# Key projections of the next pass in quarters, spread over the end of the second cross attention and the coupled network

**Profile.** The page is one execution under the profiler, slowest core; times in us unless marked ns, Lnnn a source line. Parts: engine busy times, 40 slices in busy tenths (PEclk is TensorE's granted clock), DMA queues, the critical chain, the costliest instruction groups (busy, mean ns, idle before and its releaser), DMA issues.

```text
span 1115.5 us, 19646 instructions
## 1 busy us (share of the span) xinstructions
PE 1031.1 (92%) x7176; PEld 676.5 (61%) x7184; DVE 798.7 (72%) x1880; ACT 636.3 (57%) x1728; POOL 311.6 (28%) x666
## 2 busy tenths in 40 slices
PE   9999899999899999999889999999889998898886
PEld 4577457855566655775547745775455665577463
DVE  3684886668697588648788588666869758864777
ACT  2582655385586357459468355647647724644833
POOL 1274102341065301142118420224105730224110
PEclk9999999999999999999999999999999999999999
DMA  9340000000010000000000000000000000000000
GB/s 342 87 150 1 20 10 1 1 1 2 1 39 1 20 2 9 1 1 1 1 20 20 1 20 1 10 1 1 1 1 20 2 1 1 1 1 1 2 1 20
DMA packets 16431, 22.78 MB, mean 20 GB/s; under 512 B 2256, under 2 KB 14032, under 8 KB 16208
## 3 DMA queue, kind: packets, MB, share of 16 engines
q1 hardware_dynamic: 15472, 20.85, 5.7%
q10 hardware_dynamic: 864, 0.68, 0.2%
HBM read 19.42 MB, written 2.10 MB: 19 GB/s over the span
## 4 chain that ended last, share of the span: by engine, by line
PE 52%; DVE 27%; ACT 11%; issue 6%; POOL 3%; DMA 1%; ACTq 0%; DVEq 0%; POOLq 0%
PE PS L534 8%; PE PS L941 4%; PE PS L706 4%; ACT work L1400 3%; PE PS L692 3%; PE PS L655 3%; ACT work L1626 3%; PE PS L910 2%; DVE stat L1764 2%; PE PS L565 2%; PE PS L672 2%; PE PS L801 2%; DVE maxx L1970 2%; PE PS L509 2%; DVE work L1975 2%
## 5 line engine op out<-in xcount | busy, mean ns | idle before, releaser
L2363 POOL TENSOR_TENSOR rstd<-var,minus_half 128x2 f32<-128x2 f32 x64 | 45.8, 716 | 528.1 <-DVE var L1777 528.1
L1626 ACT ACTIVATE work<-PS,nmax 120x256 f32<-120x256 f32 x256 | 118.5, 487 | 18.3 <-DVE nmax L2201 17.6
L2201 DVE TENSOR_REDUCE nmax<-PS 120x2 f32<-120x512 f32 x128 | 82.4, 686 | 36.0 <-PE PS L941 35.9
L1400 ACT ACTIVATE work<-PS,nmax 128x256 f32<-128x256 f32 x176 | 81.7, 487 | 16.3 <-DVE nmax L1837 16.1
L1837 DVE TENSOR_REDUCE nmax<-PS 128x2 f32<-128x512 f32 x128 | 82.4, 679 | 10.6 <-PE PS L655 10.6
L2377 POOL TENSOR_SCALAR work<-work,inv 128x256 f32<-128x256 f32 x176 | 81.6, 483 | 0.0
L2358 POOL TENSOR_TENSOR pool_pause<-minus_half 128x1 f32<-128x1 f32 x96 | 28.6, 298 | 179.3 <-DVE inv L1844 91.2
L655 PE MATMUL PS<-work 64*128 64x256 f32 x512 | 70.0, 397 | 5.9 <-ACT work L1400 5.6
L1353 ACT COPY turned_a<-PS 128x512 f32<-128x512 f32 x24 | 14.2, 590 | 99.7 <-PE PS L509 99.7
L655 PEld LDWEIGHTS PS<-work 64*128 64x128 f32 x512 | 44.6, 186 | 26.8 <-ACT work L1400 14.7
L706 PE MATMUL PS<-wo,work 128*128 128x256 f32 x256 | 58.5, 384 | 0.0
(11 more groups left out here) (276 smaller groups left out, 2536.3 us busy)
## 6 DMA issues: line engine op xcount, KB each, us to landing
xa<-in_x_dram SPq DMA_DIRECT2D x4, 512.0 KB, 4.0
out_dram<-x_room SPq DMA_DIRECT2D x7, 256.0 KB, 2.2
rows<-in_rows_dram SPq DMA_DIRECT2D x1, 1536.0 KB, 10.9
turned_x<-in_x_turned_dram SPq DMA_DIRECT2D x3, 512.0 KB, 3.6
late<-in_L_attn_W_dram SPq DMA_DIRECT2D x2, 768.0 KB, 8.3
wq<-in_attn_q_dram SPq DMA_DIRECT2D x1, 1024.0 KB, 9.8
wk<-in_attn_k_dram SPq DMA_DIRECT2D x1, 1024.0 KB, 11.8
late<-in_ffn_gate_dram SPq DMA_DIRECT2D x1, 1024.0 KB, 13.9
```

Source lines behind the costliest of these rows:

```text
L1400: op = act.activation(e0[u % 3][:, st, hh, :], bank(2 * (u % 2) + hh)[:, st * S:(st + 1) * S], ACT.Exp, bias=nmax0[:, u % 2, hh, st:st + 1 ...
L1626: op = act.activation(e1[:, par, r, kv, :], bank(SCORE_1[r])[0:M, kv * S:(kv + 1) * S], ACT.Exp, bias=nmax1[:, par, r, kv:kv + 1], accum_o ...
L2201: dve.tensor_reduce(nmax1[:, par, r, :], bank(SCORE_1[r])[0:M, :].rearrange("p (v s) -> p v s", v=2), AX.X, ALU.max, negate=True).then_inc ...
```

**Timings so far.**

| what | before |
|---|---|
| median of three runs | 1117.15 us |
| profiled execution, its own time | 1117.21 us |
| its span | 1115.5 us |
| mean granted TensorE clock | 0.995 |
| TensorE matmul busy | 1031.1 us, 92% |
| VectorE busy | 798.7 us, 72% |
| ScalarE busy | 636.3 us, 57% |
| chain that ended last, by engine | PE 52%, DVE 27%, ACT 11%, issue 6%, POOL 3% |

**Computes.**

```python
def _L0_attn_ref(x, kernel, WO):          # x: 8 x 256 x 256, 16 heads of 64
    q = einsum('bsm,hmd->bhsd', x, kernel[0])
    k = einsum('bsm,hmd->bhsd', x, kernel[1])      # the key projections
    v = einsum('bsm,hmd->bhsd', x, kernel[2])
    attn = softmax(einsum('bhsd,bhtd->bhst', q, k) * scale)
    ...
def _L1_ffn_ref(x, ...):                  # the coupled network
    gf = _global_net(x.mean(axis=1, keepdims=True), ...)     # 3 layers
    out = x
    for _ in range(3):
        tf = _coupling_net(out, ...)      # 4 layers: gelu, gelu, gelu, sigmoid
        combined = 0.7 * gf + 0.3 * tf
        coupling = 0.1 + adaptive_range * (combined - 0.5) * 2.0
        out = out + coupling * _twist(out)
    return out
```

**Change tried.** A key projection can now be issued in four quarters: one sequence (256 columns) and one weight block each. `keys0` takes quarters, and `keys0_whole` keeps the form with 512 columns, one weight block at a time. The second half of key 1 moves from the middle of the score loop of the second cross attention to behind it, with its copy on ScalarE. Key 2 uses the 512-column form in the same place. The first quarter of key 3 goes ahead of the last turn of the cross attention, the other three stay behind it. Key 4, which stood whole at the start of the coupled network, is dealt out over four places in its first part, and its copy moves behind `global_3(1)`. Key 5 stays. Key 6, two halves before, becomes four quarters, two of them earlier. Key 7 is computed in quarters in its old places.

```diff
-            def keys0(it, j, halves=(0, 1)):
+            def keys0(it, j, quarters=(0, 1, 2, 3)):
-                if 0 in halves:
+                if 0 in quarters:
...
-                for k in halves:
-                    mm = pe.matmul(bank(KEY_FILL[j]), wk0[:, k, j * P:(j + 1) * P], turned_x[:, k, :],
-                                   start=(k == 0), stop=(k == KD - 1))
-                if 1 in halves:
+                for b in range(NB):
+                    for k in range(KD):
+                        if KD * b + k in quarters:
+                            mm = pe.matmul(bank(KEY_FILL[j])[:, b * S:(b + 1) * S], wk0[:, k, j * P:(j + 1) * P],
+                                           turned_x[:, k, b * S:(b + 1) * S], start=(k == 0), stop=(k == KD - 1))
+                if 3 in quarters:
+                    mm.then_inc(k0_done.sem, 1)
+
+            def keys0_whole(it, j, half):
+
+                if half == 0:
+                    pe.wait_ge((q0_kept if j == 0 else k0_kept).sem, q0_kept.at(it, J) if j == 0 else k0_kept.at(it, j))
+                mm = pe.matmul(bank(KEY_FILL[j]), wk0[:, half, j * P:(j + 1) * P], turned_x[:, half, :],
+                               start=(half == 0), stop=(half == KD - 1))
+                if half == KD - 1:
                     mm.then_inc(k0_done.sem, 1)
...
                 turn_c0(0)
                 if then is not None:
-                    keys0(then, 4)
+                    keys0(then, 4, (0,))
...
                 net_2(it, 0, 0)
                 global_net_2(it, 0)
+                if then is not None:
+                    keys0(then, 4, (1,))
                 turn_c0(1)
...
                 net_1(it, 1)
                 global_net_1(it, 1, then)
+                if then is not None:
+                    keys0(then, 4, (2,))
                 net_2(it, 0, 1)
                 net_1_crossed(it, 1)
                 global_net_2(it, 1)
                 net_3(it, 0, 1)
                 global_net_3(it, 1)
+                if then is not None:
+                    keys0(then, 4, (3,))
                 net_2(it, 1, 0)
...
                 net_2(it, 1, 1)
+                if then is not None:
+                    keys0(then, 6, (0,))
                 net_3(it, 1, 1)
+                if then is not None:
+                    keys0(then, 6, (1,))
                 net_2(it, 2, 0)
                 net_4(it, 1, 1)
                 net_3(it, 2, 0)
                 if then is not None:
-                    keys0(then, 6, (0,))
+                    keys0(then, 6, (2,))
                 else:
                     spin(1)
                 net_4(it, 2, 0)
                 if then is not None:
-                    keys0(then, 6, (1,))
+                    keys0(then, 6, (3,))
...
-                    if then is not None and n in (12, 16, 20, 24):
-                        keys0(then, (n - 12) // 8, (1 - n // 4 % 2,))
+                    if then is not None and n in (12, 16, 20):
+                        keys0_whole(then, (n - 12) // 8, 1 - n // 4 % 2)
...
+                else:
+                    keys0_whole(then, 1, 1)
                 weigh_1(it, 2 * GX - 1)
                 turn_back(it, 1)
                 if then is not None:
-                    keys0(then, 2)
+                    keys0_whole(then, 2, 0)
+                    keys0_whole(then, 2, 1)
+                    keys0(then, 3, (0,))
                 else:
                     spin(4)
                 turn_normed(it, "z0", aff, 1)
                 if then is not None:
-                    keys0(then, 3)
+                    keys0(then, 3, (1, 2, 3))
...
-                    if then is not None and n in (18, 26):
-                        keep_k0(then, (n - 18) // 8)
+                    if then is not None and n == 18:
+                        keep_k0(then, 0)
                     if n == 25:
                         keep(it, "z0", 0)
+                if then is not None:
+                    keep_k0(then, 1)
                 load_table(ACT.Gelu)
...
                 keep_c0(0)
-                if then is not None:
-                    keep_k0(then, 4)
                 gelu_1(0, 0)
...
                 global_3(1)
+                if then is not None:
+                    keep_k0(then, 4)
                 gelu_2(1, 0)
```

More of the change, by code:

```diff
@@ L1053, in coupled_ffn @@
                 if then is not None:
-                    keys0(then, 5, (0,))
+                    keys0_whole(then, 5, 0)
                 else:
@@ L1058, in coupled_ffn @@
                 if then is not None:
-                    keys0(then, 5, (1,))
+                    keys0_whole(then, 5, 1)
                 else:
@@ L1114, in attn0 @@
                 else:
-                    keys0(it, J - 1, (0,))
+                    keys0(it, J - 1, (0, 1))
                     scores0(it, 1, last)
-                    keys0(it, J - 1, (1,))
+                    keys0(it, J - 1, (2, 3))
                     turn_final(last, 1)
```

**Estimate beforehand.** No engine is full; a chain of short TensorE, ScalarE and VectorE steps releasing each other sets the time. 0.48 + 0.43 + 0.5 - 0.1 = 1.3 us a pass, 3.9 us in three, gives 1113.2 us, between 1110.8 and 1115.8.

**After the run.** The kernel needs nearly the same time, 0.41% less.

The changed kernel takes 1112.89 us (median of six runs, 1111.14 to 1114.24), the kernel before 1117.12 us in the same six rounds: a ratio of 0.9959, with a 95% interval of 0.9949 to 0.9969. That is 4.2 us less. The profiled execution of the changed kernel took 1113.01 us.

The account below looks back on a forecast made before the run.

Parts of the forecast that it names:

- The copy of key 1: End of the second cross attention: ScalarE's copy, moved behind the last exponential, saves 0.48 us a pass.
- A quarter of key 3 ahead of the turn: Between last turn and output projection: a quarter moved ahead, where TensorE waits for VectorE's norm, saves 0.43 us a pass.
- A quarter instead of a half of key 6 before the fourth layer of the last cycle: Last cycle of the coupled network: the half ended 0.5 us after the layer's input was ready; 0.5 us less a pass.
- Key 4 dealt out over four places: Start of the coupled network: key 4 holds only sequence 0 back, the chain runs through sequence 1's norm; counted as nothing.
- A loss of 0.1 us a pass where the quarters are tight: New quarters, about 0.47 us each, mostly fit into waits; perhaps 0.1 us a pass lost where one is tighter.
- the third term: Key 6 before the fourth layer of the coupled network's last cycle: a quarter there instead of a half, 0.5 us less.
- The rival: Half-clock stretches on the coupled network's matmuls in every pass, about 2 us each, eat the gain: 1119 us.

**Why the prediction came out right.**

The kernel went from 1117.12 to 1112.89 us, ratio 0.9959 (0.9949 to 0.9969), and 1113.2 us had been forecast, between 1110.8 and 1115.8 us. The cause is three small pieces of work for the next pass (the copy of its key projection 1, a quarter of projection 3, a quarter of projection 6) that stood on the chain of waits and now stand in waits of their engine, in each of three passes. VectorE, whose program is the same in both kernels, shows it: how much earlier its instructions start in the changed kernel, its lead, grows by 0.49, 0.41 and 0.43 us at exactly three places of a pass, 1.33 us a pass, 4.0 us in three. Elsewhere it moves by a few hundredths at a time, other than at the clock's half-speed stretches and at the start (last point). Each of the three moves, made alone, shows its own step and no other.

- The copy of key 1: forecast 0.48 us less a pass, because ScalarE's 0.48 us copy stood between the exponentials at the end of the second cross attention. Right: with the copy alone moved the kernel took 1115.05 us against 1116.91 us, with steps of 0.49 to 0.51 us. Moving the half of key 1's matmuls that feeds it added no gain (0.48 to 0.50 us a pass with both): it went from a place where TensorE had slack (its wait for VectorE grew from 0.18 to 1.24 us) into the wait at the end of the loop, which fell from 1.33 to 0.28 us. The forecast took that wait for one for the exponentials; it lasts until VectorE has scaled the values by their sums, about 0.7 us longer, and with that the 1.05 us of matmuls had room in it.
- A quarter of key 3 ahead of the turn (TensorE's transpose of the normed rows): forecast 0.43 us, measured 0.40 to 0.41 us with that move alone, 1115.9 us against 1117.37 us. Right. VectorE had waited 0.32 us for the output projection and now does not wait; the gain ends about where that wait ends.
- A quarter instead of a half of key 6 before the fourth layer of the last cycle: forecast 0.5 us, measured 0.43 to 0.44 us with that move alone, 1115.57 us against 1117.37 us. The mechanism was right and the size a little off: the gelu that feeds the layer was taken to be ready near 304.1 us and the half to end 0.5 us later. In the changed kernel the layer starts 0.05 us after the gelu's end (302.70 + 0.47, then 303.22); the same reckoning before gives 303.68 + 0.47 + 0.05 = 304.20 us, 0.42 us ahead of the 304.62 us at which it had started.
- Key 4 dealt out over four places, counted as nothing because the chain runs through the norm of sequence 1: right. Alone it gave 1116.71 us against 1116.91 us (ratio 0.9999, 0.9989 to 1.001), and the changed kernel with key 4 whole again took 1112.8 us. Dealing it out made the first layer of sequence 0 start about 0.6 us earlier in each pass, for nothing.
- A loss of 0.1 us a pass where the quarters are tight: not there. One quarter did push a second layer back by 0.05 us (TensorE 292.83 to 291.91 us, a lead of 0.92, where VectorE's lead is 0.97), and the next VectorE step shows none of it. The quarters themselves took more than the forecast 0.47 us: in the changed kernel the next matmul starts 0.53 us (291.38 to 291.91) and 0.63 us (302.59 to 303.22) after a quarter's start, and they fitted into the waits even so. The loss of 0.1 us was a term that was not there. It is luck that it made up for the 0.07 us by which the third term was too large: 1.41 - 0.1 = 1.31 us forecast, 1.33 us measured.
- The rival, that thinner stretches bring the clock down and eat the gain: it did not come about. Half-clock stretches did not add up to more in the changed kernel's profiled execution (mean granted clock 0.996 against 0.995), and over its six runs the clock was 0.996 to 0.998, in 29 runs of the kernel before 0.993 to 0.998. One such stretch on the coupled network's matmuls cost 1.7 us in an execution of the kernel with key 6 alone moved; the forecast had put about 2 us. The half clock at 267 us in the first pass is gone in the changed kernel, but it is gone too in the kernels in which only key 3 or only key 4 was moved, which leave TensorE's work ahead of it as it was. So its absence, worth 0.45 us, is not to be put down to the change; in the two profiled executions it is offset by a start that was 0.44 us later, seen on VectorE at 27 us, ahead of anything that the change touches.

The overview page of the Trainium skill (Trainium Architecture — The Big Picture, section Inside one NeuronCore) says that engines have instruction streams of their own and meet only at semaphores; the runs agree with it, as 1.05 us of TensorE's work moved between two of its waits changed nothing, and a 0.48 us copy moved on ScalarE changed 0.49 us.

**What to carry to other kernels.**

Work for a later stage that is slotted into a tight stage costs only what lies on the chain at its place: look for it there piece by piece, and cut a piece to the size of the wait that takes it. A piece's gain ends when the next engine's own wait is used up, so the short waits (0.32 and 0.40 us on VectorE here, for gains of 0.41 and 0.43 us) tell the size ahead of time, to within 0.1 us. Where another engine runs the same program before and after, the differences of its start times give gains of 0.4 us per place to within a few hundredths, far below what whole-kernel times could tell.

**What the runs showed of the hardware.**

The half-clock stretches of TensorE come and go between executions of nearly the same program, and their price depends on where they fall. Two windows of the profiled execution of the kernel in which only key 6 was moved (PEclk is the number after the five engines):

```profile
285.00:287.00 2.00, 2.00 (x6) 1.43 (x5) 0.99 (x3) 0.47 (x1) 0.00 (x0) 0.59 0.00 0
287.00:289.00 2.00, 2.00 (x8) 1.60 (x7) 1.90 (x4) 0.00 (x0) 0.00 (x0) 0.56 0.00 0
```

and TensorE there:

```profile
282.75 0.66 PE L509 MATMUL PS<-ident,x_room 128*128 128x128 f32 x4 [0.70 <-DVE x_room L2207]
...
284.68 0.70 PE L1013 MATMUL PS<-work,n_w_wide 64*128 64x256 f32 x2 [0.39 <-ACT work L1684]
285.31 3.68 PE L521 MATMUL PS<-turned_a,late 128*128 128x256 f32 x8
```

A granted clock near 0.5 is the lower of the two levels, 1.2 GHz in place of 2.4 GHz. It followed waits of 0.70 and 0.39 us, and the first layer of sequence 1 took 3.68 us; the lead fell by 1.7 us, more than the whole change gains in a pass. In the profiled execution of the kernel before, the waits of 0.70 and 0.39 us are the same, the clock stays full behind them, and the layer takes 1.99 us:

```profile
285.60 1.99 PE L521 MATMUL PS<-turned_a,late 128*128 128x256 f32 x8
```

The kernel with only the copy of key 1 moved lost 1.7 us at the same place. The one with only key 4 moved lost 1.6 us at 937 us, in the last pass, where the granted clock was 0.51 and a group of eight matmul records (L534) took 3.64 us for 1.99 us in the kernel before. A stretch costs less elsewhere: 0.45 us at 267 us in the kernel before, and 0.33 us at 534 us in the one with the copy alone moved. In the last pass, which the change does not touch, a half-clock stretch stands at 1052 us in the profiled execution of the kernel before, and near 1048 us in the changed one, and is missing in five of the six experiments' profiled executions; without it the kernel is about 1.5 us further ahead there (with only key 3 moved, the lead goes from 1.1 to 2.6 us).

The Trainium skill (TensorE: Matmul & The Clock Gate, section What's actually happening) says that the monitor behind the clock runs freely and does not restart with the kernel, so that the slow matmuls at a kernel's start vary from run to run. The traces here agree in that such stretches stand at different places in kernels that are alike up to there; what decides it in a single execution was not tried. It is the likely source of the spread, 1115.36 to 1119.18 us over 29 runs of the kernel before, and with it of the wide intervals of the single moves' ratios, about as wide as their gains. That is not shown, as only one execution of each kernel has a trace.
